# Constant bf16 products on TensorE in the waits for four layer norms and the first weights

## The diff under test

A helper `busy` issues n products of 128 (stationary) by w columns of a constant bf16 table on 96 partitions into a bank that holds nothing at that time; no one reads the results. It is called at the start of the program with `selx`, which GpSimd first sets to ones (w = 256), again behind the first transposes, and with `selb` (w = 512) around the transposes of the three later layer norms. There are 46 products at the start, 15 at the norm before the experts, 27 at the norm behind them and 12 at the last one. The two turns of the transposes' loops are written out.

```diff
--- before.py
+++ after.py
@@ -240,11 +240,19 @@
                     last.then_inc(S("units_done"), 1)
 
 
+            def busy(bank, n, tile=selb, w=512):
+
+                for _ in range(n):
+                    mm(bank[:, 0:w], tile[:, 0:P], tile[:, 0:w], start=True, stop=True)
+
+            pe.wait_ge(S("selx_set"), 1)
+            busy(B[0], 32, selx, 2 * P)
             pe.wait_ge(S("con_loaded"), 16)
             for h in range(2):
                 pe.wait_ge(S("xn_ready"), h + 1)
                 transposes(tiles(xn, h), B[6 + h]).then_inc(S("xn_tr"), 1)
 
+            busy(B[0], 14, selx, 2 * P)
             pe.wait_ge(S("xnT0_saved"), 1)
             ring_unit(0, 0, B[2], xnT, start=True, stop=False, ks=FRONT)
             pe.wait_ge(S("xnT1_saved"), 1)
@@ -429,9 +437,13 @@
             out_unit(C_WO, 1, attnT, stop=True)
 
 
-            for h in range(2):
-                pe.wait_ge(S("xl_ready"), h + 1)
-                transposes(tiles(nodes, h), B[6 + h]).then_inc(S("xl_tr"), 1)
+            busy(B[2], 10)
+            pe.wait_ge(S("xl_ready"), 1)
+            transposes(tiles(nodes, 0), B[6]).then_inc(S("xl_tr"), 1)
+            busy(B[2], 1)
+            pe.wait_ge(S("xl_ready"), 2)
+            transposes(tiles(nodes, 1), B[7]).then_inc(S("xl_tr"), 1)
+            busy(B[2], 4)
             pe.wait_ge(S("cols_loaded"), 16)
             pe.wait_ge(S("pooled_ready"), 2)
             for k in range(KT):
@@ -516,9 +528,12 @@
             down(1, 1)
 
 
-            for h in range(2):
-                pe.wait_ge(S("xn2_ready"), h + 1)
-                transposes(tiles(nodes, h), B[4 + h]).then_inc(S("xn2_tr"), 1)
+            busy(B[2], 25)
+            pe.wait_ge(S("xn2_ready"), 1)
+            transposes(tiles(nodes, 0), B[4]).then_inc(S("xn2_tr"), 1)
+            pe.wait_ge(S("xn2_ready"), 2)
+            transposes(tiles(nodes, 1), B[5]).then_inc(S("xn2_tr"), 1)
+            busy(B[2], 2)
 
             def l1(j, bank, lhsT, **kw):
                 c = R_L1 + j
@@ -605,9 +620,13 @@
                    stop=True).then_inc(S("x3_done"), 1)
 
 
-            for h in range(2):
-                pe.wait_ge(S("xl3_ready"), h + 1)
-                transposes(tiles(nodes, h), B[4 + h]).then_inc(S("xl3_tr"), 1)
+            busy(B[2], 10)
+            pe.wait_ge(S("xl3_ready"), 1)
+            transposes(tiles(nodes, 0), B[4]).then_inc(S("xl3_tr"), 1)
+            busy(B[2], 1)
+            pe.wait_ge(S("xl3_ready"), 2)
+            transposes(tiles(nodes, 1), B[5]).then_inc(S("xl3_tr"), 1)
+            busy(B[2], 1)
             pe.wait_ge(S("moe_loaded"), 16)
             hm = agg[:, :, :].rearrange("p k n -> p (k n)")
 
@@ -1205,6 +1224,7 @@
         @block.gpsimd
         def _(pool):
 
+            nc.gpsimd.memset(selx[:, :], 1.0).then_inc(S("selx_set"), 1)
             pool.wait_ge(S("b4_free"), L_GNN + 1)
             pool.wait_ge(S("b5_free"), L_GNN + 1)
             va = ept[:, :].rearrange("p (g n) -> p g n", n=65)
```

## What the kernel has to compute

```python
xn = _layernorm(x)
x = x + gnn0(xn, edge_index, edge_attr_256, ...)   # 3 message passing layers, then attention of 8 heads
      + mix0(xn, w_qkv, w_proj, b_proj)            # linear attention of 12 heads
x = x + ffn0(_layernorm(x), ...)                   # 2 of 4 experts, chosen from the pooled row
xn = _layernorm(x)
x = x + gat(gat(xn)) + mix1(xn)                    # two graph attention layers, linear attention
x = x + moe(_layernorm(x), ...)                    # 1 of 8 small experts for each node

def _layernorm(x, axis=-1, eps=1e-05):
    m = jnp.mean(x, axis=axis, keepdims=True)
    v = jnp.var(x, axis=axis, keepdims=True)
    return (x - m) / jnp.sqrt(v + eps)
```

## Where the time went without the edit

| what | value |
|---|---|
| time, median of 3 runs | 363.94 us (363.13 to 365.5) |
| span of the profiled execution | 361.4 us |
| TensorE matmul busy | 337.8 us (93%) |
| VectorE / ScalarE busy | 136.3 us (38%) / 71.9 us (20%) |
| share of TensorE in the chain that ended last | 91% |
| HBM read, mean rate | 89.81 MB, 250 GB/s |
| TensorE's transposes waiting for the norm's last operation on VectorE | 9.8 us in 3 waits, the longest 5.5 us |
| the same for the norm of `x` at the start | 6.5 us in 1 wait |
| TensorE waiting for the first weight chunk | 1.4 us in 1 wait |

### Profiler output for the unedited kernel

One profiled execution on the slowest core, in us unless ns is written; L12 is line 12 of the kernel. 1 busy time (PEld: TensorE's weight loads), 2 busy tenths in 40 slices (PEclk: granted clock), 3 DMA queues, 4 the chain that ended last, 5 costly groups with the idle time before them and its releaser, 6 DMA issues.

```text
span 361.4 us, 3473 instructions
## 1 busy us (share of the span) xinstructions
PE 337.8 (93%) x1314; PEld 213.0 (59%) x1314; DVE 136.3 (38%) x255; ACT 71.9 (20%) x136; POOL 4.3 (1%) x9
## 2 busy tenths in 40 slices
PE   1999999999999999999996999999984999999796
PEld 1587656665665565567764555656643566575373
DVE  2840204102320325814404389999015131051323
ACT  2200002000100012213111435522201212124311
POOL 0000000000000001000000100000000000000000
PEclk9999999999999999999998799999996999999899
DMA  8999998868785877777994699997783061000001
GB/s 253 402 364 333 423 414 311 276 247 277 266 327 208 324 276 279 269 264 295 378 453 175 253 424 424 422 353 281 292 304 124 2 215 46 0 0 2 0 0 44
DMA packets 11702, 90.37 MB, mean 250 GB/s; under 512 B 1797, under 2 KB 2309, under 8 KB 2858
## 3 DMA queue, kind: packets, MB, share of 16 engines
q1 hardware_dynamic: 11690, 90.21, 66.6%
HBM read 89.81 MB, written 0.39 MB: 250 GB/s over the span
## 4 chain that ended last, share of the span: by engine, by line
PE 91%; DVE 4%; DMA 2%; issue 1%; ACT 1%; SPq 0%; ACTq 0%; DVEq 0%
PE B L229 68%; PE B L209 4%; PE B L618 3%; PE B L463 2%; DMA ring<-in_chunks 2%; PE B L267 2%; PE B L222 2%; PE B L295 1%; PE B L279 1%; PE B L629 1%; DVE st L871 1%; PE B L282 1%; PE B L217 1%; DVE nodes L883 1%; PE B L257 0%
## 5 line engine op out<-in xcount | busy, mean ns | idle before, releaser
L229 PE MATMUL B<-ring,nodT 128*128 128x384 f32 x288 | 96.5, 486 | 0.0
L229 PEld LDWEIGHTS B<-ring,nodT 128*128 128x128 f32 x288 | 53.7, 190 | 35.0 <-issue 2.3
L229 PE MATMUL B<-ring,zh 128*128 128x384 f32 x144 | 47.6, 486 | 0.0
L229 PEld LDWEIGHTS B<-ring,zh 128*128 128x128 f32 x144 | 26.9, 190 | 17.4
L229 PE MATMUL B<-ring,xnt 128*128 128x384 f32 x96 | 35.3, 518 | 1.4 <-DMA ring<-in_chunks 1.4
L871 DVE BATCH_NORM_STATS2 st<-B 128x6 f32<-128x384 f32 x12 | 6.8, 566 | 70.8 <-PE B L229 68.5
L229 PEld LDWEIGHTS B<-ring,xnt 128*128 128x128 f32 x96 | 19.2, 204 | 14.8 <-issue 4.2
L229 PE MATMUL B<-ring,agg 128*128 128x384 f32 x72 | 23.7, 486 | 0.0
L229 PE MATMUL B<-ring,mix 128*128 128x384 f32 x72 | 23.6, 486 | 0.0
L1093 DVE RECIPROCAL ept<-agg 128x384 f32<-128x384 f32 x8 | 20.4, 2553 | 0.3
L670 ACT ACTIVATE std<-mv,con 128x1 f32<-128x1 f32 x8 | 2.4, 295 | 90.1 <-DVE mv L878 72.5
(11 more groups left out here) (221 smaller groups left out, 330.5 us busy)
## 6 DMA issues: line engine op xcount, KB each, us to landing
ring<-in_chunks SPq DMA_DIRECT2D x64, 1152.0 KB, 5.2
moe<-in_moe_w SPq DMA_DIRECT2D x1, 4608.0 KB, 27.1
vec<-in_vecs SPq DMA_DIRECT2D x1, 2304.0 KB, 11.3
early<-in_chunks SPq DMA_DIRECT2D x2, 1152.0 KB, 15.8
moe<-in_edge SPq DMA_DIRECT2D x1, 2048.0 KB, 13.1
zh<-in_w_edge SPq DMA_DIRECT2D x1, 768.0 KB
early<-in_bias_rows SPq DMA_DIRECT2D x1, 576.0 KB, 26.1
X<-in_x SPq DMA_DIRECT2D x2, 192.0 KB, 2.4
```

Of the source, the lines that this page charges most:

```text
L229: last = mm(bank[:, 0:HALF], lhsT[:, k, :], chunk[:, k * HALF:(k + 1) * HALF], start=start and k == 0, stop=stop and k == KT - 1)
```

## Timing with the edit

New time over old: 0.986, so faster.

The changed kernel takes 358.17 us (median of 4, 356.78 to 358.59) beside 363.53 us for the kernel before on the same chip: ratio 0.986, 95% interval 0.9821 to 0.9899, 5.4 us faster. The span of the profiled execution falls from 361.4 to 356.8 us.

What follows compares the result with a forecast made beforehand. TensorE was taken to bound the kernel, with 91% of the chain. Gains of 1.6, 2.6, 2.2 and 1.8 us sum to 8.2 off 363.94, that is 355.7, stated as 356.0 us, 8 in 10 between 353.5 and 360.0.

Steps and rivals of the forecast that it cites:

- the clock at three norms: Layer norms: the granted clock averages 0.57 behind a 2.1 us idle; constant products in the waits should keep it up.
- The constant products at the later norms: In waits of 2.1 and 5.5 us: 224 ns per 512 columns, filling 2.2 and 5.6 us, costing nearly nothing.
- The forecast's way to the other side: Products do not hold the clock, run at 0.45 us each, overrun waits by 2 us: 370 us; slower 0.04.
- The norm behind the experts: Second norm: 22 products took 9.31 us instead of 7.1, so 2.2 us to gain.
- the last norm: Final layer norm: 12 products of 512 columns took 7.09 us, 5.2 at full rate, so 1.8 us to gain.
- The norm before the experts: Transposes, logits, keep-x and first expert product ran slow; route chain hides part; 2.6 us gain, expert products starting that much sooner.
- The start: First products: 16 took 8.03 us instead of 5.2, 2.9 us at stake; waiting for the second bias part leaves 1.6 us.

## Looking back

### Why the prediction was right in its mechanism and too large in two terms

**The main cause: the clock at three norms, as forecast.** The change makes the kernel 5.4 us faster (363.53 to 358.17), because TensorE keeps its full clock of 2.4 GHz over the three later norms. Before, it stood idle for 2.1, 5.5 and 2.1 us there, the granted clock fell to 0.50 (1.2 GHz), and the work behind ran at half rate for 3 to 7 us; after, it is 1.00 at all three. Constant products of 8 columns in the same places, as many instructions with little work of the array, let the clock fall to 0.50 and took 362.14 us beside 362.48, no gain. The products of 512 columns without those at the start took 358.36 beside 362.48. That the array's work and not the number of instructions holds the clock here is thus shown by a run. The timed runs agree: on one chip eleven runs of the kernel before spread from 360.53 to 364.02 us, with mean granted clocks of 0.990 to 0.976, and six of the changed kernel from 356.31 to 356.85, at 0.998 to 1.000. The Trainium skill, page "TensorE: Matmul & The Clock Gate", section "What's actually happening", says: "the default state is throttled, and activity releases the throttle". The traces agree, with 0.50 behind the idle waits and 1.00 behind the filled ones.

**The constant products at the later norms cost nearly nothing, as forecast.** 224 ns were forecast for one of 512 columns; ten took 2.16 us in the chain. They fitted the waits: counted from the start of VectorE's normalisation, the transposes began after 0.73, 0.53 and 0.73 us at the three norms before, and after 0.75, 0.54 and 0.75 us in the changed kernel. The forecast's way to the other side, products that run slow at 0.45 us each and overrun the waits by 2 us, was also put too small at the second norm: 25 of them would take 11.25 us in a wait of 5.5. At the start the forecast rate of 56 ns for 128 columns did not hold. There 32 products of 256 columns took 5.39 to 6.96 us (168 to 218 ns each instead of 112), and the first transposes began 1.0 to 1.5 us behind the start of VectorE's normalisation instead of 0.6. In three of the four traces the first chunk or the bias part came later still, so that this cost nothing there.

**The norm behind the experts and the last norm: right in size.** Forecast 2.2 and 1.8 us, measured 2.3 and 1.7. The rule used was the measured time of the slow products less their time at full clock (323 ns for 384 columns). It works where TensorE has nothing else to wait for right behind the norm.

**The norm before the experts: forecast 2.6 us, measured 1.1.** This term was mis-sized. TensorE's own work did shrink: the four products that carry the nodes' rows into the experts' output banks (keep-x) went from 2.92 to 1.49 us. But the prediction let the first expert product start that much sooner, with only part hidden behind the routing on VectorE. The product needs two registers with the chosen experts, which TensorE loads once VectorE has found them. From the choice to the product 1.9 us pass: the choice is found at 199.19 us and the first expert product starts at 201.08, while the keep-x products ended at 200.04. Before, this delay was hidden under slow products that ended at 201.30. In all five traces with the clock held, 1.88 to 1.92 us pass, and TensorE is idle for 1.0 us of it. That the register load takes this time is read from the code and the gap, and no run left the load out; but SyncE, which loads the same two registers, issues its next transfer 1.96 to 1.97 us behind the choice in the kernel before and in the same five. The choice itself came only 0.3 us sooner (5.15 us behind the end of attention instead of 5.47), since the chain to it runs mostly over VectorE's normalisation and pooling, which did not shorten; with four constant products taken away ahead of the router's logits, these started only 0.05 us sooner.

**The start: forecast 1.6 us, measured between nothing and 1 us.** This term was mis-sized as well. The prediction had the bound right, that the bias products wait next for the second part of the bias table from VectorE; but it took one trace's arrival times as fixed. The part is ready 10.3 us behind the cast of the node indices, and the cast waits for a transfer. The first bias product starts at 22.37, 21.36, 21.43 and 20.46 us in the four traces with products at the start (mean 21.4) and at 21.85, 21.58, 22.03 and 20.46 in the four without (mean 21.5). What the products did reach is the rate: the first 24 chunk products took 7.74 to 9.67 us with them and 9.39 to 10.94 without. In the first trace of the changed kernel most of that was lost, as the chunk landed 2.2 us after the constant products had ended and the clock fell to 0.50 once more; in two others, where the clock held, 0.9 and 1.0 us went into the wait for the bias part. With the products at the start alone the kernel took 363.10 us beside 362.48 for the kernel before, ratio 1.0023 (0.9997 to 1.0049).

**What stays open.** The index cast starts at 10.02 to 11.18 us with products at the start and at 9.66 to 10.25 us without. The ranges overlap, and no run tells whether the products delay the first transfers or whether these vary by themselves. The timed runs point to some gain of the start on top of the norms: the whole change took 1.1 us less than a kernel on the same chip with products at the later norms only and four of them left out (356.56 to 357.62 us). The whole change with 20 more products at the start took 0.8 us less than one with products at the later norms only (357.57 to 358.36). But products at the start alone took 0.6 us more than the kernel before. The intervals of the ratios overlap in both pairs, and the kernel before itself spreads by 4 us, so the size is open between nothing and 1 us. Behind the first bias product the five traces with the clock held at the norms take the same time, 334.3 to 334.5 us, so what differs between them is the start.

**The range.** The sum forecast 355.7 and the text 356.0; 358.17 lies inside 353.5 to 360.0. The sum of 8.2 us was 2.8 us above the measured 5.4; the 1.5 us too much at the norm before the experts and the 1.6 us at the start account for that and a little more.

### What to carry to other kernels

Where TensorE carries the chain and idles, here for 2.1 us and more, look at the granted clock behind the wait: the loss is the slow work that follows, and constant products of full width in the wait give it back. Before counting it all, ask for each slow stretch what else must be ready when it ends (a register load, another engine's result, a transfer), because the gain stops there. A term at the start of a program, where transfers land at times that move by a microsecond and more from run to run, should not be taken from one trace.

### What the runs showed of the hardware that was not expected

- Where TensorE loads two registers from a value that VectorE has just written, its next product starts 1.9 us behind that value (1.88 to 1.92 us in five traces), and the profile shows the last 1.0 us as "issue" with no releaser.
- Products of 8 columns with their weight loads did not hold the clock: 25 of them took 0.77 us of a 5.5 us wait, and the clock fell as without them.
- Near the start of the program the recorded granted clock is not to be relied on. It is 1.00 in the first 5 us, but in a second profiled execution of the changed kernel the 32 products of 256 columns took 6.71 us (210 ns each), and the 14 behind the transposes 1.69 us (121 ns). It is 1.00 from 10 to 15 us in the kernel before too, where 16 products of the first units took 8.03 us, 502 ns each instead of 323:

```profile
10.00:15.00 5.00, 5.00 (x9) 2.59 (x8) 4.93 (x5) 1.86 (x1) 0.00 (x0) 1.00 1.02 426
```

The Trainium skill, page "TensorE: Matmul & The Clock Gate", section "Seeing it yourself", warns that such clock records are not to be fully trusted; here the durations agree with that.
